# Macaron layer on eight cores: first weight piece loaded between tokens 1 and 2, gate products of two row tiles first, maxima further ahead of the scores

## The chip, the cores and the metric

The kernel runs on the 8 cores of one Trainium2 chip. Each core computes the whole layer for one of the 8 sequences of the batch, with the same weights, and no core waits for another. The metric is the device time of the slowest core in microseconds (us).

## What is computed

```python
x = x + 0.5 * ffn(layernorm(x))          # x: 8 x 512 x 512, fp32; one 512 x 512 per core
x = x + attention(layernorm(x))          # 16 query heads, 4 key/value heads, head size 32, rotation, softmax
x = x + 0.5 * ffn(layernorm(x))
def ffn(x):
    h = silu(x @ w_gate) * (x @ w_up)    # 512 x 2048 each
    return keep_2_largest_of_4(h) @ w_down
```

Both ffn calls use the same weights. All products are fp32 in effect: each operand is split into a high and a low part, and three products (high by high, high by low, low by high) are added.

## The kernel before

**Weights.** Each weight matrix comes in pieces of 128 x 1024 values (512 KB). `load_piece` on SyncE (line 490) puts piece n into one of four stage slots; ScalarE's `high_piece` (line 582) copies its rounded high part out; the low part, stage minus high, is made by `low_piece`, on VectorE (line 693) for pieces 1 and 3 and on GpSimd (line 513) for all others. Of the first block pieces 0 and 1 are the gate weights, 2 and 3 the up weights, each piece holding half of the contraction.

**Opening.** The 512 tokens lie in four tiles of 128. Each goes through `tile_stats` on VectorE (lines 698 and 700), `inverse_deviation` on GpSimd (lines 523 to 529, two tiles at a time), `tile_norm`, which here runs on VectorE (line 704), `turn` on TensorE (four transposes, line 883), `turned_high` on ScalarE (line 586) and `turned_low` on VectorE (line 710). `keep_warm` (line 872) issues products of zeros that nothing reads. SyncE issues the four tiles, the identity, pieces 0 to 3, the two rotation tables, and then each further piece once its slot is free.

**Feed-forward.** `ffn` on TensorE goes over 4 blocks u and 4 row tiles r; `gate_up` makes 12 gate and 12 up products of 512 columns per row tile (line 907). For (u, r) = (0, 0) it works in two halves of 256 columns, each of which needs only half of the turned tokens. ScalarE's silu (line 615) and VectorE's product (line 767) take the result.

**Mixer.** The attention part is a list of steps, `MIXER`, that every engine walks through, each doing its share of a step. `FIRST_STEPS` is a table written by hand; `mixer_order` makes the rest. `("max", m)` computes scores with queries as rows only to find their maxima (VectorE, line 826); `max_split` and `max_turn` turn these into rows; `("scores", s)` computes scores with keys as rows (lines 960 and 969), `("subtract", s)` takes the maxima off (line 1057), ScalarE takes the exponential (line 677); `value` and `sum` multiply by the values and by ones (line 1073). `("project", p)` projects queries of chunk p - 3 for p from 4 on; `("rotate", p)` rotates them, on GpSimd in three operations (lines 336 to 342), and `("split", p)` parts them into high (ScalarE, line 658) and low (GpSimd, line 357). Maxima 0 to 7 are of chunk 0, 8 to 15 of chunk 1, and so on; maxima of chunk 1 need split 4, those of chunk 2 need split 5. `PAIR_OF` gives each such step one of three pairs of PSUM banks (a fourth during maxima 4 to 8), the one whose last user is oldest. Where a max step stands just before a scores step, TensorE issues their products in turns (`BESIDE`), on different rows of the array. `normalise` sets off transposes on VectorE (lines 841 and 847) once a chunk's sums are done.

Of the kernel before, what the change touches and what calls it, by code (L numbers as in the profile page):

```python
# [28 lines left out]
def macaron_layer(nc, ident_dram, cos_dram, sin_dram, x_in, weights, x_out):  # L29
# [39 lines left out]
    WARM_UP = 20  # L69
    WARM_BETWEEN = {1: 4, 3: 8}  # L70
# [3 lines left out]
    with ctx:  # L74
# [284 lines left out]
        def wait_split(eng, p):  # L359
# [12 lines left out]
                       ("scores", 1), ("subtract", 1), ("max", 6), ("scores", 2), ("subtract", 2), ("max", 7),  # L372
                       ("scores", 3), ("subtract", 3), ("split", 4), ("max_split", 1), ("max", 8), ("max_turn", 1),
# [9 lines left out]
        def mixer_order():  # L383
            found = list(FIRST_STEPS)
            scores = len([step for step, _ in found if step == "scores"])
            maxima = len([step for step, _ in found if step == "max"])

            def add_maxima():
                nonlocal maxima
                if maxima < MAX_STEPS:  # L390
                    found.append(("max", maxima))
                    maxima += 1

            def add_scores(wanted, with_maxima):
                nonlocal scores
                if scores <= wanted:
                    if with_maxima:
                        add_maxima()
                    found.append(("scores", scores))
                    found.append(("subtract", scores))  # L400
                    scores += 1
                elif with_maxima:
                    add_maxima()

            for j in range(UNITS):
                g, kt = divmod(j, TILES)
                wanted = last_scores(min(j + 1, UNITS - 1))
                turns = kt == TILES - 1 and g < CHUNKS - 1
                if turns:
                    add_maxima()  # L410
                    found += [("max_turn", g + 2), ("sum", j)]
                if g == 0 and not turns:
                    add_maxima()
                else:
                    add_scores(wanted, not turns)
                found.append(("value", j))
                if turns:
                    found.append(("normalise", g))
                add_scores(wanted, True)
                if not turns:  # L420
                    found.append(("sum", j))
                if kt == 0 and g > 0:
                    found.append(("o_split", g - 1))
                if j == 0:
                    found += [("split", 5), ("project", 6), ("rotate", 6)]
                if j == 2:
                    found.append(("split", 6))
                if j in SPLIT_W_AT:
                    found.append(("split_w", SPLIT_W_AT[j]))
                if kt == TILES - 2 and g < CHUNKS - 1:  # L430
                    assert maxima >= (g + 2) * 2 * TILES
                    found.append(("max_split", g + 2))
# [49 lines left out]
        def _(sync):  # L482
# [10 lines left out]
            for t in range(TILES):  # L493
                sync.dma_start(x[:, t, :], tile(x_in, t)).then_inc(x_loaded[t], 16)
            sync.dma_start(ident[:], ident_dram).then_inc(ident_loaded, 16)
            for n in range(SLOTS):
                load_piece(n)
            for table, dram in ((cos, cos_dram), (sin, sin_dram)):
                sync.dma_start(table[:], dram).then_inc(tables_loaded, 16)
            for n in range(SLOTS, PIECES):  # L500
                load_piece(n)
# [7 lines left out]
        def _(pool):  # L509
# [40 lines left out]
            for t in range(0, TILES, 2):  # L550
                inverse_deviation(0, t, 2)
            for n in SPLITS_BEFORE:
                low_piece(n)
# [24 lines left out]
        def _(act):  # L578
# [111 lines left out]
        def _(dve):  # L690
# [97 lines left out]
            for t in range(TILES):  # L788
                dve.wait_ge(x_loaded[t], 16)
                tile_stats(0, t)  # L790
            for t in range(TILES):
                tile_norm(0, t)
            for t in range(TILES):
                turned_low(0, t)
                if t == 1:
                    low_piece(1)
# [68 lines left out]
        def _(pe):  # L865
# [20 lines left out]
            def gate_up(f, u, r):  # L886
# [95 lines left out]
            for t in range(TILES):  # L982
                turn(0, t)
                keep_warm(WARM_BETWEEN.get(t, 0))
# [160 lines left out]
```

## Time and profile before

| | us |
|---|---|
| median of 3 runs (lowest, highest) | 423.31 (423.14, 423.79) |
| the profiled execution's own time | 422.81 |
| its span, slowest core (core 3) | 421.0 |
| spans of cores 0, 1, 2, 4, 5, 6, 7 | 418.1, 416.6, 415.7, 420.7, 420.4, 418.7, 418.6 |

| core | 0 | 1 | 2 | 3 | 4 | 5 | 6 | 7 |
|---|---|---|---|---|---|---|---|---|
| granted TensorE clock, mean | 0.988 | 0.992 | 0.996 | 0.980 | 0.980 | 0.984 | 0.988 | 0.988 |

On core 3 TensorE is busy 398.7 us (95% of the span), its weight loads 298.5, VectorE 224.9, GpSimd 180.1, ScalarE 169.4. A busy TensorE is not one at full speed: the granted clock tells whether the same product takes its usual time or twice that. An engine's row in the timeline ends with the idle time just before it and with what ended that. All times below are from the start of the span of core 3.

### The profile page before, as it was taken

The numbers are of one execution on the slowest core, as the hardware profiler recorded it, in microseconds if no ns is written. First come the engines' busy times: TensorE is split into PE (matmuls) and PEld (weight loads), VectorE is DVE, ScalarE is ACT, GpSimd is POOL, SyncE is SP. The second block draws the span as 40 slices with busy tenths as digits, with TensorE's granted clock in tenths as the row PEclk, the third lists the DMA queues.
The fourth block names the chain that finished last, engine by engine and source line by source line (L and its number), as shares of the span: only waits on it lengthen the run. The fifth ranks groups of instructions, "written<-read, shape, count | busy, mean of one in ns | idle before, by whom it ended". The sixth has DMA issues, their size and how long they took to land.

```text
span 421.0 us, 5581 instructions; the slowest of 8 cores (415.7 to 421.0 us)
## 1 busy us (share of the span) xinstructions
PE 398.7 (95%) x2208; PEld 298.5 (71%) x2208; DVE 224.9 (53%) x330; ACT 169.4 (40%) x227; POOL 180.1 (43%) x142
## 2 busy tenths in 40 slices
PE   7999999999999999879989888989999999999996
PEld 6888788888888787755334333569887888888884
DVE  4613929629139966334756550262168394463493
ACT  1644460560452251333455556443626416304311
POOL 3485095590463542314824242020933917604032
PEclk9999999999999996869999999999999999999999
DMA  8945045151141000000111130000440632300002
GB/s 223 280 156 196 2 135 166 56 186 61 50 160 41 0 2 0 0 2 0 52 51 51 51 102 2 0 2 2 145 154 2 202 97 101 100 2 1 0 2 100
DMA packets 9242, 30.84 MB, mean 73 GB/s; under 512 B 1024, under 2 KB 1152, under 8 KB 9216
## 3 DMA queue, kind: packets, MB, share of 16 engines
q1 hardware_dynamic: 9216, 30.48, 22.9%
q8 instruction: 18, 0.29, 0.3%
q14 instruction: 8, 0.07, 0.1%
HBM read 29.43 MB, written 1.05 MB: 72 GB/s over the span
## 4 chain that ended last, share of the span: by engine, by line
PE 72%; DVE 18%; ACT 5%; DMA 2%; issue 1%; POOL 1%; SPq 0%; POOLq 0%
PE banks L907 36%; PE banks L915 13%; PE banks L960 7%; PE banks L1073 5%; DVE neg_max L826 4%; PE banks L1018 4%; PE banks L969 2%; PE banks L974 2%; DMA stage<-weights 2%; DVE first L725 1%; DVE top L726 1%; PE banks L1000 1%; DVE mag L728 1%; DVE keep L747 1%; ACT probs L677 1%
## 5 line engine op out<-in xcount | busy, mean ns | idle before, releaser
L513 POOL TENSOR_TENSOR w<-stage,w 128x1024 fp32r<-128x1024 f32 x26 | 64.8, 2514 | 46.3 <-ACT w L582 46.3
L907 PE MATMUL banks<-xt_hi,w 128*128 128x512 f32 (+1 forms) x304 | 83.5, 358 | 1.0 <-DVE xt_lo L710 0.9
L907 PE MATMUL banks<-xt_hi,wb 128*128 128x512 f32 x256 | 80.0, 390 | 0.9 <-DVE h L767 0.9
L767 DVE TENSOR_TENSOR h<-h,banks 128x512 f32<-128x512 f32 x32 | 22.0, 686 | 97.4 <-ACT h L615 97.4
L615 ACT ACTIVATE h<-banks 128x512 f32<-128x512 f32 x32 | 19.1, 597 | 119.4 <-PE banks L907 119.4
L907 PEld LDWEIGHTS banks<-xt_hi,w 128*128 128x128 f32 x304 | 54.4, 189 | 10.4 <-DVE xt_lo L710 1.6
L826 DVE TENSOR_REDUCE neg_max<-banks 128x2 f32<-128x1024 f32 x32 | 38.9, 1222 | 33.2 <-PE banks L960 33.1
L907 PEld LDWEIGHTS banks<-xt_hi,wb 128*128 128x128 f32 x256 | 48.1, 188 | 11.8 <-DVE h L767 1.7
L907 PE MATMUL banks<-xt_lo,w 128*128 128x512 f32 (+1 forms) x152 | 54.0, 356 | 0.0
L907 PE MATMUL banks<-xt_lo,wb 128*128 128x512 f32 x128 | 49.8, 389 | 0.0
L513 POOL TENSOR_TENSOR odd<-stage,odd 128x1024 fp32r<-128x1024 f32 x8 | 21.4, 2697 | 59.0 <-ACT odd L582 59.0
L915 PE MATMUL banks<-odd 128*128 128x512 f32 x192 | 45.3, 392 | 1.3 <-POOL odd L540 1.3
L677 ACT ACTIVATE probs<-banks 128x1024 f32<-128x1024 f32 x32 | 32.6, 1024 | 33.2 <-PE banks L1057 33.1
L915 PE MATMUL banks<-w,odd 128*128 128x512 f32 x192 | 44.2, 389 | 0.0
L915 PEld LDWEIGHTS banks<-odd 128*128 128x128 f32 x192 | 35.4, 188 | 10.5 <-POOL odd L540 3.5
L513 POOL TENSOR_TENSOR wb<-stage,wb 128x1024 fp32r<-128x1024 f32 x17 | 40.3, 2397 | 5.9 <-ACT wb L582 5.9
L915 PEld LDWEIGHTS banks<-w,odd 128*128 128x128 f32 x192 | 36.0, 188 | 7.5
L960 PE MATMUL banks<-wb 32*128 32x512 f32 x192 | 31.9, 441 | 8.9 <-DVE neg_max L826 4.0
L960 PEld LDWEIGHTS banks<-wb 32*128 32x128 f32 x192 | 17.9, 195 | 28.8 <-issue 26.5
L582 ACT ACTIVATE w<-stage 128x1024 fp32r<-128x1024 f32 x28 | 28.7, 1054 | 9.2 <-DMA stage<-weights 9.2
L907 PEld LDWEIGHTS banks<-xt_lo,w 128*128 128x128 f32 x152 | 28.7, 189 | 4.0
L969 PE MATMUL banks<-wb 32*128 32x512 f32 x192 | 29.9, 424 | 0.0
(112 smaller groups left out, 544.6 us busy)
## 6 DMA issues: line engine op xcount, KB each, us to landing
stage<-weights SPq DMA_DIRECT2D x53, 512.0 KB, 3.5
residual<-tokens SPq DMA_DIRECT2D x4, 256.0 KB, 3.8
out<-residual SPq DMA_DIRECT2D x4, 256.0 KB, 2.1
cos<-cosines SPq DMA_DIRECT2D x1, 256.0 KB, 9.1
sin<-sines SPq DMA_DIRECT2D x1, 256.0 KB, 10.4
ident<-identity SPq DMA_DIRECT2D x1, 64.0 KB, 5.3
```

Of the source, the lines that this page charges most:

```text
L513: pool.tensor_tensor(piece_home(n, 1), stage[:, n % SLOTS, :], piece_home(n, 0).bitcast(FP32), ALU.subtract).then_inc(w_lo_by_pool, 1)
L582: act.activation(piece_home(n, 0), stage[:, n % SLOTS, :], ACT.Copy).then_inc(w_hi_done, 1)
L615: act.activation(h[u % 2][:, r, :], gu[:, r % 2, 0, :], ACT.Silu).then_inc(silu_done, 1)
L677: act.activation(probs[:, unit % RING, 2 * pair:2 * pair + 2, :], pair_banks(pair_of(step, index)), ACT.Exp, scale=SCALE).then_inc(exp_don ...
L767: dve.tensor_tensor(h[u % 2][:, r, :], h[u % 2][:, r, :], gu[:, r % 2, 1, :], ALU.mult).then_inc(h_done, 1)
L826: dve.tensor_reduce(neg_max[:, g % 2, t, 2 * pair:2 * pair + 2], pair_banks(pair_of(step, index)), AX.X, ALU.max, negate=True).then_inc(ma ...
L907: last = nc.tensor.matmul(gu[:, r % 2, kind, at], w[a][:, k, r, :], xt[b][:, k, at], start=k == 0 and n == 0, stop=k == KC - 1 and n == 2)
L915: last = nc.tensor.matmul(y[:, t, :], hs[a][:, r, at], w[b], start=u == 0 and r == 0 and n == 0, stop=u == LAST and r == R - 1 and n == 2)
L960: last = nc.tensor.matmul(pair_banks(pair_of("max", m))[:, i, :], q_parts[a][rows, g, t * P:(t + 1) * P], k_parts[b][rows, :], start=n == ...
L969: nc.tensor.matmul(pair_banks(pair_of("scores", s))[:, i, :], k_parts[a][rows, kt * P:(kt + 1) * P], q_parts[b][rows, g, :], start=n == 0, ...
L1018: last = nc.tensor.matmul(banks[:, bank, begin:end], w[a][:, k, columns], xt[b][:, k, begin:end], start=k == 0 and n == 0, stop=k == KC - ...
L1073: last = nc.tensor.matmul(banks[rows, bank, :], left, probs[:, index % RING, i, :], start=kt == 0, stop=kt == TILES - 1)
```

## The change

The opening is written in another order, the mixer's list is made by other rules, and the amounts of `keep_warm` change. No operation of the computation is added or removed.

```diff
-    WARM_UP = 20
-    WARM_BETWEEN = {1: 4, 3: 8}
+    WARM_UP = 15
+    WARM_BETWEEN = 12
...
-                       ("scores", 1), ("subtract", 1), ("max", 6), ("scores", 2), ("subtract", 2), ("max", 7),
-                       ("scores", 3), ("subtract", 3), ("split", 4), ("max_split", 1), ("max", 8), ("max_turn", 1),
+                       ("scores", 1), ("subtract", 1), ("split", 4), ("max", 6), ("scores", 2), ("subtract", 2), ("max", 7),
+                       ("scores", 3), ("subtract", 3), ("max_split", 1), ("max", 8), ("max_turn", 1),
...
             for j in range(UNITS):
                 g, kt = divmod(j, TILES)
...
+                if g == 0 and kt < TILES - 1:
...
+                else:
+                    splits = kt == TILES - 2 and g < CHUNKS - 1
+                    if splits:
+                        found.append(("max_split", g + 2))
+                    add_scores()
+                    if splits:
+                        found.append(("max_turn", g + 2))
+                    found.append(("value", j))
+                    add_scores()
                     found.append(("sum", j))
+                    if kt == TILES - 1 and g < CHUNKS - 1:
+                        found.append(("normalise", g))
...
                 if j == 0:
-                    found += [("split", 5), ("project", 6), ("rotate", 6)]
+                    found.append(("split", 5))
                 if j == 2:
+                    found += [("project", 6), ("rotate", 6)]
+                if j == 3:
                     found.append(("split", 6))
...
+            load_tile(0)
+            load_tile(1)
             sync.dma_start(ident[:], ident_dram).then_inc(ident_loaded, 16)
-            for n in range(SLOTS):
+            load_piece(0)
+            load_tile(2)
+            load_tile(3)
+            for n in range(1, PIECES):
                 load_piece(n)
-            for table, dram in ((cos, cos_dram), (sin, sin_dram)):
-                sync.dma_start(table[:], dram).then_inc(tables_loaded, 16)
-            for n in range(SLOTS, PIECES):
-                load_piece(n)
+                if n == 2 * SLOTS:
+                    for table, dram in ((cos, cos_dram), (sin, sin_dram)):
+                        sync.dma_start(table[:], dram).then_inc(tables_loaded, 16)
...
-            for t in range(0, TILES, 2):
-                inverse_deviation(0, t, 2)
-            for n in SPLITS_BEFORE:
-                low_piece(n)
+            inverse_deviation(0, 0, 2)
+            low_piece(0)
+            inverse_deviation(0, 2, 2)
+            low_piece(2)
...
             high_piece(0)
-            for t in range(TILES):
+            for t in range(2):
                 turned_high(0, t)
-                if t == 1:
-                    high_piece(1)
-            for n in SPLITS_BEFORE[2:]:
-                high_piece(n)
+            high_piece(1)
+            for t in range(2, TILES):
+                tile_norm(0, t)
+            for t in range(2, TILES):
+                turned_high(0, t)
+            high_piece(2)
+            high_piece(3)
...
-                begun = f == 1 and u == 0 and r < 2
-                halves = 2 if begun or (u, r) == (0, 0) else 1
-                order = [(kind, half) for kind in range(2) for half in range(1 if begun else 0, halves)]
-                for kind, half in order:
+                if u == 0 and r < 2:
+                    order = [(1, 0, 1)] if f == 0 else [(0, 1, 2), (1, 1, 2)]
+                else:
+                    order = [(0, 0, 1), (1, 0, 1)]
+                for kind, half, halves in order:
...
-            for t in range(TILES):
-                turn(0, t)
-                keep_warm(WARM_BETWEEN.get(t, 0))
+            turn(0, 0)
+            turn(0, 1)
+            keep_warm(WARM_BETWEEN)
+            gate_up_part(0, 0, 0, 0, 0, 2)
+            turn(0, 2)
+            turn(0, 3)
+            gate_up_part(0, 0, 1, 0, 0, 2)
+            gate_up_part(0, 0, 0, 0, 1, 2)
+            gate_up_part(0, 0, 1, 0, 1, 2)
```

So tiles 2 and 3 are now normalised by ScalarE, the gate products of row tiles 0 and 1 come in halves of 256 columns ahead of all up products, and the up products of both have 512 columns. In the generated part of the mixer, maxima run two steps further ahead of the scores for chunks 1 to 3, `max_split` and `max_turn` of a chunk stand one unit earlier, projection 6 stands two units later, and every pair of a maximum and scores is followed by a `value` or a `sum`.

VectorE in the opening, before (`moments` and `stats` are the layer norm's, `h` the normalised tokens, `xt_lo` the turned ones, `w` the low half of a piece):

```order
L698 BN_STATS stats<-residual 128x6 [waits x_loaded2]
L700 BN_AGGR moments<-stats 128x2 [waits stats_read]
L698 BN_STATS stats<-residual 128x6 [waits x_loaded3]
L700 BN_AGGR moments<-stats 128x2 [waits stats_read]
L704 TENSOR_SCALAR h<-residual,moments,rstd 128x512 [waits rstd_done] x4
L710 TENSOR_TENSOR xt_lo<-banks,xt_hi 128x4x128 [waits xt_hi_done] x2
L693 TENSOR_TENSOR w<-stage,w 128x1024 [waits w_hi_done]
L710 TENSOR_TENSOR xt_lo<-banks,xt_hi 128x4x128 [waits xt_hi_done] x2
L693 TENSOR_TENSOR w<-stage,w 128x1024 [waits w_hi_done]
```

and now:

```order
L721 TENSOR_SCALAR h<-residual,moments,rstd 128x512 [waits rstd_done] x2
L727 TENSOR_TENSOR xt_lo<-banks,xt_hi 128x4x128 [waits xt_hi_done] x2
L715 BN_STATS stats<-residual 128x6 [waits x_loaded2]
L717 BN_AGGR moments<-stats 128x2 [waits stats_read]
L715 BN_STATS stats<-residual 128x6 [waits x_loaded3]
L717 BN_AGGR moments<-stats 128x2 [waits stats_read]
L710 TENSOR_TENSOR w<-stage,w 128x1024 [waits w_hi_done]
L727 TENSOR_TENSOR xt_lo<-banks,xt_hi 128x4x128 [waits xt_hi_done] x2
L710 TENSOR_TENSOR w<-stage,w 128x1024 [waits w_hi_done]
```

The statistics of tiles 2 and 3 moved behind the turned low parts of tiles 0 and 1, with the low half of piece 1 right behind them.

ScalarE in the mixer around split 4 (`probs` is an exponential, `wb<-h` the high half of a split, `wb<-banks` the turned maxima, `h<-banks` a projection), before:

```order
L650 ACTIVATE mag<-banks 128x512 [waits projected_v]
L677 ACTIVATE probs<-banks 128x1024 [waits scores_done] x4
L658 ACTIVATE wb<-h 128x512 [waits rotated_by_pool]
L668 ACTIVATE wb<-banks 64x512 [waits max_turned]
L653 ACTIVATE h<-banks 128x512 [waits projected]
L677 ACTIVATE probs<-banks 128x1024 [waits scores_done] x2
```

and now:

```order
L667 ACTIVATE mag<-banks 128x512 [waits projected_v]
L694 ACTIVATE probs<-banks 128x1024 [waits scores_done] x2
L675 ACTIVATE wb<-h 128x512 [waits rotated_by_pool]
L694 ACTIVATE probs<-banks 128x1024 [waits scores_done] x2
L685 ACTIVATE wb<-banks 64x512 [waits max_turned]
L670 ACTIVATE h<-banks 128x512 [waits projected]
```

The split's copy moved ahead of two of the four exponentials.

## Rows read from the trace of the kernel before

**Rows 1.** Stretches of core 3: stretch, length, busy PE, PEld, DVE, ACT, POOL, clock, DMA.
```profile
160.00:165.00 5.00, 4.53 (x26) 3.84 (x26) 3.47 (x6) 0.42 (x1) 2.18 (x3) 0.70 0.00 0
...
180.10:183.20 3.10, 0.08 (x4) 0.07 (x2) 1.40 (x3) 1.54 (x2) 1.26 (x1) 0.88 0.00 0
183.20:190.20 7.00, 7.00 (x26) 5.07 (x26) 1.22 (x1) 0.59 (x1) 0.00 (x0) 0.57 0.00 0
190.20:269.00 78.80, 71.78 (x639) 30.27 (x642) 36.30 (x42) 41.62 (x47) 31.93 (x20) 1.00 0.13 41
```
**Rows 2.** Waits of TensorE, 145 to 300 us: who waited for whom, total, times, longest.
```profile
PE banks L960 <- DVE neg_max L826: 4.0, 12, 1.2
PE banks L960 <- POOL wb L357: 3.0, 1, 3.0
PE banks L1073 <- ACT probs L677: 1.5, 2, 1.1
...
PE banks L1033 <- DVE mag L838: 1.3, 1, 1.3
```
**Rows 3.** Timeline of ScalarE in the opening: start, us, instruction, idle before and releaser.
```profile
9.83 1.06 ACT L582 ACTIVATE w<-stage 128x1024 fp32r<-128x1024 f32 x1 [7.81 <-DMA stage<-weights]
...
11.75 1.06 ACT L582 ACTIVATE w<-stage 128x1024 fp32r<-128x1024 f32 x1
...
20.80 0.60 ACT L615 ACTIVATE h<-banks 128x512 f32<-128x512 f32 x1 [3.71 <-PE banks L907]
...
26.26 0.60 ACT L615 ACTIVATE h<-banks 128x512 f32<-128x512 f32 x1 [2.97 <-PE banks L907]
```
**Rows 4.** Timeline of VectorE in the opening.
```profile
3.67 0.69 DVE L698 BATCH_NORM_STATS2 stats<-residual 128x6 f32<-128x512 f32 x1 [3.67 <-DMA residual<-tokens]
...
8.40 0.97 DVE L704 TENSOR_SCALAR h<-residual,moments,rstd 128x512 f32<-128x512 f32 x2
...
11.41 1.29 DVE L710 TENSOR_TENSOR xt_lo<-banks,xt_hi 128x512 fp32r<-128x512 f32 x2 [0.29 <-ACT xt_hi L586]
12.84 1.62 DVE L693 TENSOR_TENSOR w<-stage,w 128x1024 fp32r<-128x1024 f32 x1
```
**Rows 5.** Timeline of GpSimd in the opening.
```profile
5.53 0.19 POOL L523 TENSOR_TENSOR shifted<-moments,eps 128x2 f32<-128x2 f32 x1 [3.97 <-DVE moments L700]
...
6.73 0.20 POOL L529 TENSOR_TENSOR offset<-minus_mean,rstd 128x2 f32<-128x2 f32 x1 [0.17 <-POOL rstd L526]
...
10.97 2.42 POOL L513 TENSOR_TENSOR w<-stage,w 128x1024 fp32r<-128x1024 f32 x1 [0.25 <-ACT w L582]
```
**Rows 6.** Timeline of TensorE in the opening.
```profile
9.06 1.06 PE L883 MATMUL banks<-ident,h 128*128 128x128 f32 x8 [1.20 <-DVE h L704]
```
**Rows 7.** DMA issued by SyncE in 2.5 to 2.7 us: count, size, us to landing.
```profile
ident<-identity SPq DMA_DIRECT2D x1, 64.0 KB, 5.3
```
**Rows 8.** Normalising by ScalarE (line 591): count, ns min/median/max.
```profile
L591 ACT ACTIVATE h<-residual,offset,rstd x8: 802/814/817, 145.3 to 286.0; 128x512 f32<-128x512 f32 x8
```
**Rows 9.** Timeline of ScalarE and of GpSimd around split 4.
```profile
176.63 1.96 ACT L677 ACTIVATE probs<-banks 128x1024 f32<-128x1024 f32 x2 [1.48 <-PE banks L1057]
179.06 2.14 ACT L677 ACTIVATE probs<-banks 128x1024 f32<-128x1024 f32 x2 [0.46 <-PE banks L1057]
181.10 0.62 ACT L658 ACTIVATE wb<-h 128x512 fp32r<-128x512 f32 x1
...
176.87 1.27 POOL L342 TENSOR_TENSOR h<-h 128x512 f32<-128x512 f32 x1
181.80 1.26 POOL L357 TENSOR_TENSOR wb<-h,wb 128x512 fp32r<-128x512 f32 x1 [3.65 <-ACT wb L658]
```
**Rows 10.** Timeline of TensorE later in the mixer: one max, one max_turn, two scores side by side.
```profile
206.64 0.97 PE L960 MATMUL banks<-wb 32*128 32x512 f32 x6
207.54 0.66 PE L1033 MATMUL banks<-ident,mag 128*128 128x128 f32 x4
...
253.73 1.00 PE L969 MATMUL banks<-wb 32*128 32x512 f32 x12
```

More of the change, by code:

```diff
@@ L392, in add_maxima, with add_scores @@
                     maxima += 1
-            def add_scores(wanted, with_maxima):
+            def add_scores():
                 nonlocal scores
[L396 to L400, printed above, removed]
+                if scores < SCORE_STEPS:
+                    add_maxima()
+                    found.extend((("scores", scores), ("subtract", scores)))
@@ L401, in add_scores @@
                     scores += 1
-                elif with_maxima:
-                    add_maxima()
             for j in range(UNITS):
                 g, kt = divmod(j, TILES)
[L407 to L413, printed above, removed]
-                else:
-                    add_scores(wanted, not turns)
@@ L416, in mixer_order @@
[L416 to L420, printed above, removed]
+                if g == 0 and kt < TILES - 1:
+                    if kt == 0:
+                        add_maxima()
+                    else:
+                        add_scores()
+                    if kt == TILES - 2:
+                        found.append(("max_split", 2))
+                    found.append(("value", j))
+                    if kt == 0:
+                        add_scores()
+                    else:
+                        add_maxima()
+                    if kt == TILES - 2:
+                        found.append(("max_turn", 2))
+                    found.append(("sum", j))
+                    if kt != 1:
+                        add_maxima()
+                else:
+                    splits = kt == TILES - 2 and g < CHUNKS - 1
+                    if splits:
+                        found.append(("max_split", g + 2))
+                    add_scores()
+                    if splits:
+                        found.append(("max_turn", g + 2))
+                    found.append(("value", j))
+                    add_scores()
@@ L429, in mixer_order @@
                     found.append(("split_w", SPLIT_W_AT[j]))
-                if kt == TILES - 2 and g < CHUNKS - 1:
-                    assert maxima >= (g + 2) * 2 * TILES
-                    found.append(("max_split", g + 2))
             assert scores == SCORE_STEPS and maxima == MAX_STEPS
@@ L491, in load_piece, with load_tile @@
                                ).then_inc(stage_loaded[n % SLOTS], 16)
-            for t in range(TILES):
+            def load_tile(t):
                 sync.dma_start(x[:, t, :], tile(x_in, t)).then_inc(x_loaded[t], 16)
+            load_tile(0)
+            load_tile(1)
             sync.dma_start(ident[:], ident_dram).then_inc(ident_loaded, 16)
-            for n in range(SLOTS):
+            load_piece(0)
+            load_tile(2)
+            load_tile(3)
+            for n in range(1, PIECES):
                 load_piece(n)
-            for table, dram in ((cos, cos_dram), (sin, sin_dram)):
-                sync.dma_start(table[:], dram).then_inc(tables_loaded, 16)
-            for n in range(SLOTS, PIECES):
-                load_piece(n)
+                if n == 2 * SLOTS:
+                    for table, dram in ((cos, cos_dram), (sin, sin_dram)):
+                        sync.dma_start(table[:], dram).then_inc(tables_loaded, 16)
             for t in range(TILES):
@@ L786, in ffn, with first_stats @@
                 masked_low(f, LAST, 1)
-            for t in range(TILES):
+            def first_stats(t):
                 dve.wait_ge(x_loaded[t], 16)
                 tile_stats(0, t)
-            for t in range(TILES):
+            for t in range(2):
+                first_stats(t)
+            for t in range(2):
                 tile_norm(0, t)
-            for t in range(TILES):
+            for t in range(2):
                 turned_low(0, t)
-                if t == 1:
-                    low_piece(1)
+            for t in range(2, TILES):
+                first_stats(t)
+            low_piece(1)
+            for t in range(2, TILES):
+                turned_low(0, t)
             low_piece(3)
@@ L888, in gate_up @@
                 wait(pe, h_done, step_count(f, u, r) - 2)
-                begun = f == 1 and u == 0 and r < 2
-                halves = 2 if begun or (u, r) == (0, 0) else 1
-                order = [(kind, half) for kind in range(2) for half in range(1 if begun else 0, halves)]
-                for kind, half in order:
+                if u == 0 and r < 2:
+                    order = [(1, 0, 1)] if f == 0 else [(0, 1, 2), (1, 1, 2)]
+                else:
+                    order = [(0, 0, 1), (1, 0, 1)]
+                for kind, half, halves in order:
                     last = gate_up_part(f, u, r, kind, half, halves)
@@ L981, in _ @@
             pe.wait_ge(ident_loaded, 16)
-            for t in range(TILES):
-                turn(0, t)
-                keep_warm(WARM_BETWEEN.get(t, 0))
+            turn(0, 0)
[7 more added lines that the diff above has]
+            gate_up_part(0, 0, 1, 0, 1, 2)
             ffn(0)
```

## The prediction, made blind

> **What bounds the kernel now.** The page's first two parts come first: TensorE is busy 95% of the span, so time comes off only where it stands still, where it runs at half clock, or where its products are delayed by other engines. Then the stretches show where that is. In [rows 1] the reader is to see two kinds of loss: 3.10 us at 180.1 in which TensorE does 0.08 us of work, and the 7.00 us behind it in which it is fully busy at a granted clock of 0.57, that is mostly at 1.2 GHz and not at 2.4. From 190.2 to 269.0 the clock is whole and TensorE idles 78.80 - 71.78 = 7.0 us. The table of waits names the releasers [rows 2]: 3.0 us once for the low half of split 4 on GpSimd, 4.0 us in 12 waits for maxima on VectorE (up to 1.2 each), 1.5 us for exponentials, 1.3 for the maxima's split. Last, the timelines of the opening, since the change rewrites it: row tile 0 is done when the silu begins at 20.80, row tile 1 at 26.26 [rows 3], and 24 products of 512 columns lie between, 0.2275 us each; one of 256 columns is taken as half, 0.12.
>
> **The opening, step by step.** I follow core 3. Two tiles' statistics begin at 3.67 [rows 4] and end just before GpSimd starts at 5.53, 1.7 us in all; nothing changes there. GpSimd needs 5.53 to 6.93 for the deviations [rows 5]. VectorE then normalises tiles 0 and 1 (0.97) at 6.6 to 7.6, as soon as the deviation itself is there, no longer behind two more statistics at 8.40, and the eight transposes (1.06, [rows 6]) end at about 8.3. Piece 0 is now fourth in the queue with 1.11 MB moved by its end, as much as when the identity landed: 2.57 + 5.3 = 7.9 [rows 7], against 9.8 before [rows 3]. ScalarE: high half and two turned tiles take 11.75 - 9.83 = 1.9 us [rows 3], so 7.9 to 8.95 and to 9.9. GpSimd: low half 8.95 to 11.4 (2.42). VectorE: turned low parts (1.29) 9.5 to 10.8, statistics of tiles 2 and 3 (1.70) to 12.5. Piece 1 lands when it did, at or before 11.75 [rows 3]; its high half is ready by 12.3 to 12.8, so its low half starts on VectorE at 12.5 or soon after.
>
> Here two engines meet. At 12.84 VectorE's low half began while GpSimd's ran until 13.39, and took 1.62 us, ending 1.07 after the other [rows 4, 5]: I read that as the two standing in each other's way, 1.07 alone. So VectorE takes 12.5 to 13.6, GpSimd's second deviation group (1.4 us) 13.6 to 15.0, the norms of tiles 2 and 3 on ScalarE (0.81 each, [rows 8]) end at 16.6, the transposes at 17.0. TensorE meanwhile makes six gate products at 11.4, six at 13.6, and waits. From 17.0 it has 36 products of 256 columns (4.3) and 24 of 512 (5.5): row tile 1 is done at 26.8, against 26.2 now. The up weights do not hold it: high halves until 19.6, GpSimd's low half until 21.0, VectorE's until 22.1, wanted at 21.3 and 22.7. That cover is 0.3 and 0.6 us thick, and gone if the halves come later. Net **+0.6**. Were GpSimd not held up, it would be -0.4. The next pieces are issued at 11.4 and 13.6, earlier than before; the rotation tables come behind piece 8 and are wanted only in the mixer; dropping five warm products removes no work that anything waits for.
>
> And the clock. Between 12.1, when the first six products end, and 17.0 TensorE works 1.8 of 4.9 us (six products and eight transposes). In 160 to 165 it was busy 4.53 of 5 us and the clock fell to 0.70 on the average [rows 1], so sparse work lets it fall. The price is half of each stretch at 1.2 GHz with work to do. The nearest row is 7.00 us at 0.57, 6.0 us at half clock. I take a fall that covers 2.2 us of work, **+1.1**; ends 0 and 3.0. The Trainium skill puts it otherwise ("TensorE: Matmul & The Clock Gate", section "HAM oscillation"): the clock is lost over idle gaps of TensorE, and gaps are to be kept short. By it the opening, whose gaps are 1.5 us, would stay at 2.4 GHz and cost +0.6; the row at 160, with hardly any idle time, speaks against an idle gap being needed.
>
> **Split 4.** The rotation is done at 178.14, but the high copy waits on ScalarE behind the exponentials of 179.06 to 181.20 [rows 9]. Ahead of those it runs right behind the first two (end 178.6), until 179.2; the low half (1.26) until 180.5; max 8 begins at 180.55 and not at 183.16: **-2.6** (ends -3.0, if all of the wait goes, and -2.0). The two delayed exponentials end at the same 181.2, and scores 4, the first to want their banks, comes 4 us later.
>
> **The clock behind it.** Max 8 (0.90 until the next begins), the turn (at most 0.66, [rows 10]) and project 5 (12 products of 0.2275 and some start-up, 2.9) with 0.25 us of waiting for the maxima's split take 4.7 us at full clock, from 183.16 to 190.19 they took 7.0: **-2.3**, if the short wait of 0.45 us that stays does not let the clock fall (ends 0 and -2.4).
>
> **The rest of the mixer.** The work is the same, 18 maxima beside scores and 5 alone behind project 5 in both orders. Of the 7.0 idle us these go [rows 2]: 1.2 twice, where two such pairs followed each other without a value step between; 1.3 in front of the last max_turn; 1.1 in front of value 12. The other ten waits for maxima share 4.0 - 2.4 = 1.6 us, 0.16 each, and nine like them stay, 1.5 us. New ones come. VectorE now does its three normalise operations in front of a maximum that the next scores wait for, for chunks 0 and 1: I take 1.0 us each, near the longest wait of that kind (1.2). Project 6's shuffle stands in front of max 18: 0.65, half of the same. With 0.3 in front of value 0 (0.4 before, what is left of the 1.5) that makes 4.4 in place of 7.0. But scores 25 and 26 no longer run side by side (12 products in 1.00, [rows 10]; 6 take 0.90), so one scores step with its subtraction, 1.1 us, comes back: **-1.5**. Unknown here is the order's effect on ScalarE, where split 5's copy now stands ahead of exponential 6; I find it ready at 192.5 and wanted at 192.6, so ends +1.0 and -3.0.
>
> **Sum.** +0.6 + 1.1 - 2.6 - 2.3 - 1.5 = -4.7, from the profiled execution's own 422.81 to 418.1; the median of the runs stood 0.5 above that, so 418.6, and I give 418.5. Cores with less half clock gain less but are 2 to 5 us shorter, so core 3's kind stays the slowest.
>
> **Rivals.**
> (a) The opening is free: the clock holds there, or GpSimd isn't held up. Then -6.4 to -6.8 in all, 416.5. For it speaks the short gap; against it the row at 160. This is also where the skill's rule leads: 422.81 + 0.6 - 6.4 + 0.5 = 417.5. Chance 0.22.
> (b) The clock falls in the mixer all the same, since the stretch of max 8 and the turn stays thin. Then 418.5 + 2.3 = 420.8. Chance 0.1.
> (c) The new order only exchanges waits behind 190: VectorE's normalise or ScalarE's early split hold TensorE as long as the old waits did. 418.5 + 1.5 = 420.0. Chance 0.1.
> (d) Slower: the clock, lost in the opening, stays at half through the gate and up products from 17.0 on, because waits for turned tokens and low halves keep them thin. All 9.8 us of them would take twice as long: 423.3 + 0.6 + 9.8 - 6.4 = 427.3. It decides from 11.8 us of half clock over work on, half of which outweighs the mixer's 6.4 less 0.6. The longest stretch near half clock that shows is 6.0 us of 7.00. Chance 0.05.
> (e) The change doesn't do what it says: max 8 still waits as long, as another operand comes last. VectorE's maxima are ready at 181.6 only, which max 8 doesn't need and the turn behind it does. Inside (b); no chance of its own.
> (f) More comes off than I see, under 415.5. Chance 0.05.
>
> **How the numbers follow.** The forecast has 0.48, over 417.3 to 420.0 by the ends of the clock's price in the opening; (a) 0.22, (b) 0.1, (c) 0.1, (d) 0.05, (f) 0.05. The range reaches down into (a), to 415.8, and up over (b), to 421.2. A measurement of this kernel tells about 0.2%, 0.8 us, from no change. Faster has all but (d) and the upper edge of (b) and (c): 0.92; within 0.2% 0.03; slower 0.05.
>
> **What would show it.** Of the slowest core: the wait of max 8 for the low half near 0.5 us and project 5 at clock 1.0 about 5 us earlier relative to project 4; the silu of row tile 1 at 27 to 28.5 and a clock below 1 between 13 and 22; TensorE's idle time behind project 5 near 4.3 us. Wrong would be: the silu of row tile 1 before 26.3; a half-clock stretch behind max 8; a wait for exponentials above 1 us in chunk 0. A time above 422 would refute the account as a whole.

## The result, and the profile after

The changed kernel takes 419.31 us (median), against 423.47 for the kernel before on the same chip: a ratio of 0.9896, 95% interval 0.9877 to 0.9916. It is faster by 1.0%, where 418.5 was forecast. (Some executions of this program, of before and after alike, are disturbed and take some 4 to 11% longer; the ratios and their intervals leave them out, the medians do not.) The profiled execution took 419.57 us, its slowest core, 1, has a span of 417.8, and all that follows is read there unless another core is named.

The span and the cores' clocks come first. In the page's slices of TensorE and its granted clock, the reader is to see, counting the slices from 1, that one dip is left in the mixer (slice 17) and that there is a new one in slices 2 and 3, with TensorE busy for only half of slice 2.

```profile
PE   8599999999999989989989899989999999999996
...
PEclk9789999999999999699999999999999999999999
```

The stretches of core 1 (columns as in [rows 1]) put numbers to it.

```profile
10.00:17.00 7.00, 2.96 (x15) 2.21 (x14) 3.94 (x7) 3.08 (x4) 4.01 (x4) 0.95 0.78 269
17.00:24.00 7.00, 6.54 (x35) 6.25 (x34) 2.33 (x3) 5.56 (x7) 2.30 (x3) 0.56 0.34 94
182.10:184.90 2.80, 2.39 (x30) 1.57 (x30) 2.72 (x3) 2.69 (x4) 1.64 (x2) 1.00 0.00 0
184.90:189.90 5.00, 4.87 (x34) 3.58 (x36) 2.11 (x4) 1.73 (x3) 0.00 (x0) 1.00 0.01 3
189.90:269.00 79.10, 75.14 (x649) 32.70 (x642) 37.30 (x46) 41.11 (x48) 31.91 (x20) 1.00 0.13 41
```

**The mixer gained.** The 3.10 us of standing still and the 7.00 at a clock of 0.57 [rows 1] are gone: in front of max 8 TensorE waits 0.40 us, and max 8, the turn and project 5 run at clock 1.00. From max 8's start to the next max they now take 189.28 - 184.85 = 4.4 us, and took 7.0. Project 5 now ends 17.5 us behind the start of project 4 (171.81), and ended 22.5 us behind it (167.69 on core 3). After it TensorE idles 79.10 - 75.14 = 3.96 us, and idled 7.0. Three rows of TensorE's timeline bound the stretch from max 8 to the next max:

```profile
184.85 0.96 PE L984 MATMUL banks<-wb 32*128 32x512 f32 x6 [0.40 <-POOL wb L357]
...
186.36 0.47 PE L1048 MATMUL banks<-xt_hi,w 128*128 128x512 f32 x1
...
189.28 0.49 PE L984 MATMUL banks<-wb 32*128 32x512 f32 x2
```

The table of TensorE's waits from 145 to 300 us stands against [rows 2]: maxima 3.3 us in 11 waits with the longest 0.7 instead of 4.0 in 12 with 1.2; the low half of a split 0.6 for 3.0; exponentials ahead of a value step 0.4 for 1.5; the maxima's split, 1.3, is not in it any more.

```profile
PE banks L984 <- DVE neg_max L849: 3.3, 11, 0.7
...
PE banks L984 <- POOL wb L357: 0.6, 2, 0.4
PE banks L1103 <- ACT probs L694: 0.4, 1, 0.4
```

Around split 4 (compare [rows 9]) ScalarE's high copy stands at 182.78, between the exponentials, and GpSimd's low half follows it from 183.47 to 184.75; max 8 starts at 184.85.

```profile
180.92 1.96 ACT L694 ACTIVATE probs<-banks 128x1024 f32<-128x1024 f32 x2 [1.45 <-PE banks L1087]
182.78 0.62 ACT L675 ACTIVATE wb<-h 128x512 fp32r<-128x512 f32 x1
183.36 2.16 ACT L694 ACTIVATE probs<-banks 128x1024 f32<-128x1024 f32 x2
```

**The opening lost.** The silu of row tile 1, at 26.26 in [rows 3], begins at 31.54 here. ScalarE's timeline shows piece 0 used at 10.79, on the core where before it was used at 9.78, and two gaps behind it:

```profile
10.79 1.06 ACT L596 ACTIVATE w<-stage 128x1024 fp32r<-128x1024 f32 x1 [8.77 <-DMA stage<-weights]
11.76 1.06 ACT L600 ACTIVATE xt_hi<-banks 128x512 fp32r<-128x512 f32 x2
13.37 1.06 ACT L596 ACTIVATE w<-stage 128x1024 fp32r<-128x1024 f32 x1 [0.55 <-DMA stage<-weights]
17.67 1.52 ACT L605 ACTIVATE h<-residual,offset,rstd 128x512 f32<-128x512 f32 x2 [3.24 <-POOL offset L543]
...
31.54 0.60 ACT L629 ACTIVATE h<-banks 128x512 f32<-128x512 f32 x1 [0.23 <-PE banks L931]
```

On GpSimd the first operation of the second deviation group takes 1.08 us where the same one took 0.19 at 5.86. It ends at 16.43, and VectorE's low half of piece 1 ends at 16.37:

```profile
11.93 2.36 POOL L527 TENSOR_TENSOR w<-stage,w 128x1024 fp32r<-128x1024 f32 x1 [4.39 <-ACT w L596]
15.35 1.08 POOL L537 TENSOR_TENSOR shifted<-moments,eps 128x2 f32<-128x2 f32 x1 [1.06 <-DVE moments L717]
```

```profile
13.57 0.68 DVE L715 BATCH_NORM_STATS2 stats<-residual 128x6 f32<-128x512 f32 x1
...
15.18 1.19 DVE L710 TENSOR_TENSOR w<-stage,w 128x1024 fp32r<-128x1024 f32 x1
```

And TensorE stands still between its few products. The transposes of tiles 2 and 3 take 1.97 us, where the first eight took 1.07, and a pair of 256-column products 0.63 us at 20.73 and 0.40 at 23.24: half clock from 16.3 to 23.2.

```profile
8.45 3.00 PE L895 MATMUL banks<-wb 128*128 128x512 f32 x12
14.43 0.35 PE L931 MATMUL banks<-xt_hi,w 128*128 128x256 f32 x1 [2.98 <-POOL w L527]
...
16.43 0.58 PE L931 MATMUL banks<-xt_hi,w 128*128 128x256 f32 x1 [1.06 <-DVE w L710]
...
18.54 1.97 PE L906 MATMUL banks<-ident,h 128*128 128x128 f32 x8 [0.46 <-ACT h L605]
20.16 0.56 PE L931 MATMUL banks<-xt_hi,w 128*128 128x256 f32 x1
...
20.73 0.63 PE L931 MATMUL banks<-xt_hi,w 128*128 128x256 f32 x2
...
23.24 0.40 PE L931 MATMUL banks<-xt_hi,w 128*128 128x256 f32 x2
```

The other cores differ in when piece 0 comes: its high half starts at 7.31 to 11.43 us over the eight cores (9.64 to 10.84 before). Two of them, cores 0 and 4:

```profile
7.31 1.06 ACT L596 ACTIVATE w<-stage 128x1024 fp32r<-128x1024 f32 x1 [5.29 <-DMA stage<-weights]
...
11.43 1.06 ACT L596 ACTIVATE w<-stage 128x1024 fp32r<-128x1024 f32 x1 [9.41 <-DMA stage<-weights]
```

### The profile page after: what moved, and what is told of

It is laid out like the page before. It is cut to its first block, busy times and chain, and to the rows that moved or that the text cites. A ratio compares the mean times of both kernels' runs of the same rounds, so it can differ in the third digit from the quotient of the medians.

```text
span 417.8 us, 5571 instructions; the slowest of 8 cores (411.3 to 417.8 us)
## 1 busy us (share of the span) xinstructions
PE 397.2 (95%) x2203; PEld 298.2 (71%) x2203; DVE 222.4 (53%) x328; ACT 170.6 (41%) x229; POOL 180.4 (43%) x142
## 3 DMA queue, kind: packets, MB, share of 16 engines
q1 hardware_dynamic: 9216, 30.48, 23.2%
## 4 chain that ended last, share of the span: by engine, by line
PE 71%; DVE 17%; ACT 4%; POOL 3%; DMA 2%; issue 2%; SPq 0%; POOLq 0%
PE banks L931 37%; PE banks L939 13%; PE banks L984 5%; PE banks L1103 5%; PE banks L1048 3%; DVE neg_max L849 3%; PE banks L993 2%; DMA stage<-weights 2%; PE banks L998 2%; DVE first L742 1%; PE banks L906 1%; DVE top L743 1%; DVE mag L745 1%; DVE keep L764 1%; DVE h L771 1%
## 5 line engine op out<-in xcount | busy, mean ns | idle before, releaser
L931 PE MATMUL banks<-xt_hi,w 128*128 128x512 f32 (+1 forms) x304 | 85.1, 363 | 4.8 <-POOL w L527 3.0
L931 PEld LDWEIGHTS banks<-xt_hi,w 128*128 128x128 f32 x304 | 55.9, 195 | 13.8 <-DVE xt_lo L727 4.5
L931 PE MATMUL banks<-xt_lo,w 128*128 128x512 f32 (+1 forms) x152 | 54.9, 361 | 0.0
L694 ACT ACTIVATE probs<-banks 128x1024 f32<-128x1024 f32 x32 | 32.6, 1022 | 28.8 <-PE banks L1087 28.7
L984 PE MATMUL banks<-wb 32*128 32x512 f32 x192 | 30.1, 427 | 6.2 <-DVE neg_max L849 3.3
L596 ACT ACTIVATE w<-stage 128x1024 fp32r<-128x1024 f32 x28 | 28.5, 1052 | 10.8 <-DMA stage<-weights 10.8
L931 PEld LDWEIGHTS banks<-xt_lo,w 128*128 128x128 f32 x152 | 29.7, 195 | 4.0
L993 PE MATMUL banks<-wb 32*128 32x512 f32 x192 | 30.7, 422 | 0.0
```

What stands on the lines that cost most here:

```text
L596: act.activation(piece_home(n, 0), stage[:, n % SLOTS, :], ACT.Copy).then_inc(w_hi_done, 1)
L694: act.activation(probs[:, unit % RING, 2 * pair:2 * pair + 2, :], pair_banks(pair_of(step, index)), ACT.Exp, scale=SCALE).then_inc(exp_don ...
L931: last = nc.tensor.matmul(gu[:, r % 2, kind, at], w[a][:, k, r, :], xt[b][:, k, at], start=k == 0 and n == 0, stop=k == KC - 1 and n == 2)
L984: last = nc.tensor.matmul(pair_banks(pair_of("max", m))[:, i, :], q_parts[a][rows, g, t * P:(t + 1) * P], k_parts[b][rows, :], start=n == ...
L993: nc.tensor.matmul(pair_banks(pair_of("scores", s))[:, i, :], k_parts[a][rows, kt * P:(kt + 1) * P], q_parts[b][rows, g, :], start=n == 0, ...
```

## The experiments

Two theories stood at the start: the three effects (split 4, maxima further ahead, opening) add up, the opening as a loss; or one of them is nothing and another twice its size. Medians of before were 423.98, 423.98 and 424.01 in the three sets.

**Mixer only.** The mixer's list and planner of the change; everything ahead of the first unit as before (the diff is against the changed kernel, as wherever the text starts from it).

```diff
-            load_piece(0)
-            load_tile(2)
...
+            for t in range(TILES):
+                sync.dma_start(x[:, t, :], tile(x_in, t)).then_inc(x_loaded[t], 16)
...
```

> The mixer's list of the change, the opening of before. Theory (the mixer gives 6.4 us, the opening takes back what is missing): 423.4 - 6.4 = 417.0, with the wait of max 8 for split 4 near 0.45 us and no half clock behind it. Rival (the two parts work on each other, by the time at which each core enters the mixer, and the mixer gives only the 4.2 us of the whole change): 419.3.

Measured 416.23, ratio 0.9813 (0.9791 to 0.9836): -7.75, more than the 6.4 of my theory; the rival is out. The waits of its slowest core are those of the changed kernel's mixer, maxima 3.3 in 11 and the split 0.6 in 2. Run again in the third set:

> The mixer of the change with the opening of before, again, beside the gates-first opening on the same chip. Theory (opening of before costs the changed mixer nothing): 416.2 within 0.8.

Measured 416.43, ratio 0.9807 (0.9787 to 0.9827), -7.6. The mixer of the change is worth 7.7 us, more than the whole change, and the opening takes back some 3.

**Opening only.** The opening of the change with the mixer of before.

> The opening of the change, the mixer's list of before. Theory, from the changed kernel's trace, where row tile 1 of the slowest core is done 5 us later than before and the clock is at half on every core from 14.4 to 16.5 us on: slower by 2.5 to 5, so 426 to 428.5. Rival (the prediction's sum for the opening, +1.7): 425.1.

Measured 426.37, ratio 1.0071 (1.0043 to 1.0098): +2.4 by the medians, +3.0 by the ratio, as my theory had it. The opening of the change is slower by itself, and the rival's 425.1 lies below the interval. Its trace parts two things that come together in the changed kernel's. Piece 0's high half starts at 7.70 to 8.76 us on all eight cores, earlier than on any core before, so a late piece 0 is not what this run paid for. The clock falls in the opening on five cores; row tile 1's silu begins at 27.1 to 27.8 on the three that keep it and at 28.0 to 29.9 on those five. -7.75 + 2.4 = -5.4 and with +3.0 -4.7, against -4.2 for the whole: they add up within the intervals.

**Split 4 only.** One step of the list moves.

```diff
-   ("scores", 1), ("subtract", 1), ("max", 6), ...
-   ("scores", 3), ("subtract", 3), ("split", 4), ("max_split", 1), ("max", 8), ...
+   ("scores", 1), ("subtract", 1), ("split", 4), ("max", 6), ...
+   ("scores", 3), ("subtract", 3), ("max_split", 1), ("max", 8), ...
```

> Of the whole change only split 4 stands two scores steps earlier. Theory: the stall gives 2.6 and the clock behind it 2.3, so 423.4 - 4.9 = 418.5; the waits behind project 5 stay at 6.8 us. Rival (the clock falls there all the same): 420.8.

Measured 418.65, ratio 0.9873 (0.985 to 0.9896): -5.3, near the 418.5 of my theory. This one line gives more than the whole change does (4.2, or 4.4 by the ratio).

**Ahead only.** The planner of the change, split 4 where it was.

> Of the whole change only the generated part of the mixer's list, split 4 stays late. Theory: 1.5 off, so 421.9, with the stall of 3.0 us and the half clock behind it as before, and TensorE's waits for maxima, splits and exponentials behind project 5 down from 6.8 to about 4.4. Rival (the new order only exchanges waits): 423.4.

Measured 422.03, ratio 0.995 (0.9933 to 0.9966): -1.95, as my theory had it (421.9), and the rival's 423.4 lies outside. And -5.3 - 1.95 = -7.3, near the -7.7 of the mixer. The table of waits of its core 1 keeps the wait for split 4 and has the short maxima of the change:

```profile
PE banks L969 <- POOL wb L357: 3.2, 2, 3.0
PE banks L969 <- DVE neg_max L835: 3.0, 9, 0.7
```

The clock behind the stall tells the same in the pages' clock rows: in split 4 only one slice is down to 6, in ahead only three slices, 16 to 18, are at 7. With the stall the half clock behind it stays, without it it goes. Every core shows it: in the profiled executions of the three kernels that keep the late split (before, opening only, ahead only) each of the 24 cores enters a half-clock stretch between 179 and 186 us, and in those of the eleven others none of the 88 cores does so from 170 us to its last 2 us.

```profile
PEclk9999999999999999699999999999999999999999
```

```profile
PEclk9999999999999997779999999999999999999999
```

**Piece 0 behind the tiles.** The changed kernel, with its fourth transfer moved two places back.

```diff
-            load_piece(0)
             load_tile(2)
             load_tile(3)
+            load_piece(0)
```

> The changed kernel, with piece 0 issued behind tiles 2 and 3 again. In the changed kernel's trace piece 0 landed between 7.3 and 11.4 us on the 8 cores, and the cores where it was last were the slowest of the opening. Theory (on those it shares its time with the tiles behind it and gains nothing by its place): piece 0 lands at 9.6 to 10.9 on all cores as before, and the time is 419.3 or up to 1 less. Rival (its place in the queue is what the opening's order needs): 1.5 to 2 us slower, 421.

Measured 421.1, ratio 0.9931 (0.9911 to 0.995). My theory was wrong here and the rival right: given the rest of the new opening, the early transfer is worth 1.8 us (1.5 by the ratios). Piece 0's high half now starts at 10.06 to 10.68 on all eight cores, the norms at 16.95 to 17.56, and the silu of row tile 1 at 30.35 to 30.90. All eight cores run 6.8 us of the opening at half clock, where in the changed kernel five of them have 3.4, so part of the 1.8 is the clock's.

**The opening's holes filled.** The changed kernel, with more products on cleared operands: 20 instead of 12 ahead of the first gates, 5 between the first two groups of six, 4 and 2 at the turns of tiles 2 and 3, the later ones in another bank.

```diff
-    WARM_BETWEEN = 12
+    WARM_BETWEEN = 20
...
+                    if (f, u, r, kind, half, k) == (0, 0, 0, 0, 0, KC // 2):
+                        keep_warm(5, 3)
...
+            keep_warm(4, 3)
             turn(0, 2)
+            keep_warm(2, 3)
             turn(0, 3)
```

> The changed kernel, with products of zeros in TensorE's gaps of the opening: 20 in place of 12 behind the first two tiles, 5 between the first and the second six gate products, 4 and 2 ahead of the turns of tiles 2 and 3. Theory (the clock costs 1.5 to 2.5 us of the opening's loss): the clock stays at 1.0 on most cores until 30 us, and the time is 1 to 2 us less, 417.3 to 418.3. Rival (the late data cost it all): 419.3 or more, since the fillers themselves can stand in the way by up to 2 us.

Measured 418.82, ratio 0.9883 (0.9866 to 0.9899). The granted clock of the first 30 us is 1.00 on all eight cores, and the transposes take their 0.60 us for four. But the silu of row tile 1 still begins at 27.76 to 29.23. So the clock can be held, but the kernel gains at most 0.5 us by it, inside the intervals: less than the 1 to 2 of my theory, and not the loss of the rival. Whether the fillers cost what the clock gives or the clock costs this kernel little is not separated by this run.

**Only the order of the transfers.** Mixer of the change, opening of before, but piece 0 ahead of tiles 2 and 3.

```diff
-            for t in range(TILES):
+            for t in range(2):
                 sync.dma_start(x[:, t, :], tile(x_in, t)).then_inc(x_loaded[t], 16)
...
+            load_piece(0)
+            load_tile(2)
+            load_tile(3)
```

> The changed mixer list, the opening of before in every engine but SyncE: piece 0 is issued ahead of tiles 2 and 3. Theory (the transfers in flight share their engines, so what stands behind piece 0 lands later and piece 0 itself not reliably earlier): tiles 2 and 3 land up to 2 us later, and the time is 0.5 to 2 us above the 416.2 of the mixer list alone. Rival: same or faster.

Measured 418.88, ratio 0.9882 (0.987 to 0.9895), 2.7 above the mixer alone and above my range of 0.5 to 2. VectorE's timeline (core 2, its slowest) has the reason: tiles 2 and 3 land later, and the norms of tiles 0 and 1 stand behind their statistics, 3 us later than in [rows 4]. The clock falls too, on all eight cores (3.4 us at half on six of them, 6.8 on two), and on none in the mixer alone; how the 2.7 divide was not tried.

```profile
9.78 0.69 DVE L713 BATCH_NORM_STATS2 stats<-residual 128x6 f32<-128x512 f32 x1 [3.49 <-DMA residual<-tokens]
...
11.40 0.97 DVE L719 TENSOR_SCALAR h<-residual,moments,rstd 128x512 f32<-128x512 f32 x2
```

**Statistics ahead.** The changed kernel, with the statistics, deviations and norms of tiles 2 and 3 ahead of the work on piece 0 and 1 that they stood behind.

```diff
             inverse_deviation(0, 0, 2)
-            low_piece(0)
             inverse_deviation(0, 2, 2)
+            low_piece(0)
...
+            turn(0, 2)
+            turn(0, 3)
             gate_up_part(0, 0, 0, 0, 0, 2)
-            turn(0, 2)
-            turn(0, 3)
```

> The whole change, but VectorE takes the statistics of tiles 2 and 3 ahead of the turned low parts of tiles 0 and 1, GpSimd both groups of deviations ahead of piece 0's low half, ScalarE the norms of tiles 2 and 3 ahead of piece 1's high half, and TensorE turns tiles 2 and 3 ahead of the first gate products. Theory (the opening is late because the deviations of tiles 2 and 3 stand behind piece 0's low half and beside VectorE's low half of piece 1, and TensorE's clock falls in the holes that this leaves): the deviation group takes under 0.6 us to its root, the two tiles are turned by 15, row tile 1 is done at 26 to 28 on the mean of the cores instead of 29.5, the clock stays whole on most cores, and the time is 416.5 to 417.5. Rival (the late landing of piece 0, 7.3 to 11.4 us over the cores, sets the opening whatever the order behind it): row tile 1 stays at 29 to 30 and the time within 0.8 us of the changed kernel's, 418.6 to 420.

> The changed kernel itself beside the three others of this set on one chip. Theory: 419.3 within 0.8, a ratio of 0.988 to 0.992. Rival (its time depends on when piece 0 lands, and so on the chip): over 0.8 us away from 419.3.

Measured 0.9852 (0.9824 to 0.9879, from three executions), that is 417.7, beside 0.9879 (0.9853 to 0.9904), 418.9, for the changed kernel in the same set, which so repeats within the 0.8 us that were allowed. The deviation group is not held up any more (its first operation takes 0.19 us at 12.12 on core 1), and row tile 1 is done at 26.2 to 28.8, 27.7 on the mean. But six of the eight cores fall to half clock all the same, and the time lies just above my 416.5 to 417.5, with intervals that overlap: the order of these steps is perhaps 1 us of the opening's loss, and not all of it.

**Gate halves first.** Mixer of the change, opening of before, TensorE taking the gate halves of both row tiles ahead of their ups, which follow in their usual order.

```diff
+            for half in range(2):
+                for r in range(2):
+                    gate_up_part(0, 0, r, 0, half, 2)
```

> The changed mixer list, the opening of before in every engine but TensorE: its gate products of row tiles 0 and 1 come in halves first and the up products after them, as in the change. Theory (what the change's opening wanted is right, and its price is the order of the data): from 13.6 us on TensorE has 48 products of 256 columns and 24 of 512 without the waits of 1.4 us, so row tile 1 is done at 24.8 and not at 26.2 and the time is 416.2 - 1.4 = 414.8. Rival (the up pieces or something else holds row tile 1 as before): 416.2.

> The mixer of the change with the opening of before, gate halves of both row tiles ahead of the ups, again. Theory (the gate halves first gain the stall of row tile 0 on the up weights): 0.6 to 1.2 below the mixer-only kernel of this set, intervals apart. Rival (row tile 1 is done no earlier, 26.5 on the mean of the cores against 26.9 in the first looks, and the 0.9 us between them were the chip's): within 0.4 of it.

Measured 415.33, ratio 0.9796 (0.9784 to 0.9809), and again 415.48, ratio 0.9807 (0.9784 to 0.9831). Both medians are 0.9 below those of the mixer alone, but the second ratio equals that one's, so this gain is not settled. Row tile 1 came at 26.5 and 26.0 on the mean of the cores and not at the 24.8 that I had named; what held it was not followed up. It is the best median of all, some 4 us under the changed kernel.

Ten runs, the result's own among them, have the mixer of the change and differ in the opening alone. Set beside one another, with the start of row tile 1's silu, mean over the eight cores of the profiled execution (a time in brackets is the run's ratio times 424.0):

```
opening                            silu of row tile 1   time
gates first, second run                  26.0           415.5
gates first, first run                   26.5           415.3
before's, first run                      26.9           416.2
before's, second run                     27.0           416.4
change's, statistics ahead               27.7          (417.7)
change's, second set                     28.4          (418.9)
change's, holes filled                   28.4           418.8
change's                                 29.5           419.3
before's, piece 0 ahead of tiles         29.9           418.9
change's, piece 0 behind tiles           30.6           421.1
```

With one exception (the order of the transfers alone) the times follow the openings: what row tile 1 loses on the mean of the cores, the kernel roughly loses at its end. The silu's times are each of one execution, though, and the kernel's are over several.

## Why the prediction was right, and where not

**The number.** 418.5 against 419.3, inside the range, and by two misses of opposite sign: the opening cost about 3 instead of 1.7, and the mixer gave 7.7 instead of 6.4.

**Split 4 and the clock behind it.** The mechanism held to the row. The wait in front of max 8 is 0.40 (0.45 forecast), max 8 to the next max 4.4 us (4.7), no half clock behind it, and project 5 ends 5.0 us earlier relative to project 4 (about 5). -4.9 was forecast, the step alone measures -5.3. Ahead only shows the link: where the stall stays, the half clock stays. Rival (b) is out.

**The rest of the mixer.** -1.5 was forecast, ahead only measures -1.95, with an interval that holds both. The waits named as going (1.2 twice, 1.3, 1.1) went. What was over-priced are the new ones: I put 2.0 us on the two normalise steps and 0.65 on project 6's shuffle, but no wait for maxima is longer than 0.7 now (the one at 210.62 is 0.53), and all 11 make 3.3 us, where 9 times 0.16 and the new ones would have made 4.1. TensorE's idle time behind project 5 is 3.96, a little under the 4.3 that was named. Rival (c) is out.

**The opening: the steps that failed.** The sign that was named, the silu of row tile 1 at 27 to 28.5 on the slowest core, was missed: it stands at 31.54. The chain of steps held, but two of its sizes did not. The chain is seen by itself in the second execution of the changed kernel, where core 0 used piece 0 at 7.91 (7.9 forecast) and kept a clock of 1.00: its norms end at 14.80 + 1.52 = 16.3 (16.6 forecast) and its silu begins at 27.08 (26.8). The slowest core of that execution, core 4, stands behind it:

```profile
7.91 1.06 ACT L596 ACTIVATE w<-stage 128x1024 fp32r<-128x1024 f32 x1 [5.89 <-DMA stage<-weights]
...
14.80 1.52 ACT L605 ACTIVATE h<-residual,offset,rstd 128x512 f32<-128x512 f32 x2 [2.59 <-POOL offset L543]
...
27.08 0.60 ACT L629 ACTIVATE h<-banks 128x512 f32<-128x512 f32 x1 [0.23 <-PE banks L931]
```

```profile
9.71 1.06 ACT L596 ACTIVATE w<-stage 128x1024 fp32r<-128x1024 f32 x1 [7.70 <-DMA stage<-weights]
...
16.60 1.52 ACT L605 ACTIVATE h<-residual,offset,rstd 128x512 f32<-128x512 f32 x2 [2.77 <-POOL offset L543]
...
30.84 0.60 ACT L629 ACTIVATE h<-banks 128x512 f32<-128x512 f32 x1 [0.23 <-PE banks L931]
```

The first size is "Piece 0 is now fourth in the queue with 1.11 MB moved by its end, as much as when the identity landed: 2.57 + 5.3 = 7.9". One row of one core was carried over to eight. In the result's own execution it held on the best cores only (7.3 to 8.3 on three); on cores 1, 3 and 4 piece 0 came at 10.6 to 11.4, later than before. In the second execution it came at 7.8 to 9.7, in opening only at 7.7 to 8.8. The kernel's time is that of the slowest core, so this step should have been given a spread over the cores. The steps behind it were right in kind: on core 1 piece 0 is 2.9 us late, VectorE's low half of piece 1 2.7 (15.18 for 12.5), the end of the norms 2.6 (19.2 for 16.6), and the hold-up of GpSimd by VectorE, argued from one pair in [rows 4, 5], shows as 1.08 us for 0.19. The Trainium skill has it as a rule ("SBUF — State Buffer", section "SBUF: two separate sides"): a GpSimd operation that reads SBUF and a VectorE operation with two inputs there share a port pair that one of them holds whole, and the other blocks. The trace agrees: the two ends lie 0.06 us apart.

**The opening's clock.** This is the second size. The fall was forecast, and on all eight cores it came between 14.4 and 16.5 us. Its price was put at 1.1, for a fall over 2.2 us of work, with ends 0 and 3.0. On core 1 the fall covered 4.7 us of transposes and products (18.54 to 23.2). From the start of these transposes to row tile 1's silu it took 13.0 us, and on the core 0 above, at full clock from 15.67 on, 11.4: a price of 1.6. On the slowest cores of the second execution and of opening only, at half clock for 6.8 us, it took 13.4: a price of 2.0. Opening only weighs the two sizes: on its slowest core, 2, piece 0 was used at 8.66, 0.8 late, and the clock cost 2.0, and that kernel lost 2.4 to 3.0 all the same. So the clock's price was too low on the slowest core of each of the three executions, and the late piece 0 came on top by 0.8, 1.8 and 2.9 us. How these divide the whole kernel's +3 is not settled: a late row tile 1 on one core is not a loss of as much at its end (5 us late on core 1, 3 lost), and the fillers that hold the clock cost TensorE time themselves.

Rival (a), the opening free, is out: opening only is slower by 0.4 to 1.0%. By the Trainium skill's rule ("TensorE: Matmul & The Clock Gate", section "HAM oscillation") that the clock is lost over idle gaps, gaps of 1.5 us would have kept it. On core 1 the gap had grown to 2.98, which doesn't decide it. Core 6 does: its longest gap was 1.55 us, core 2's 1.40, and both fell at 16.2 to 16.3. So here short gaps with few products between them were enough, as the row at 160 had said, though not always: in the second execution cores 0 and 7 went through the same steps and kept the clock. Rival (d), half clock through all products, is out too: it came back at 18.7 to 23.2.

## What to carry to other kernels

Split a change into its parts before it is kept: here one moved step in the mixer was worth 5.3 us and the rewritten opening cost some 3, and the sum still looked like a gain. A transfer moved to the front of a queue takes its time from those behind it and can land at a different time on each core and in each execution, so price it by the slowest core, and look at who waits for the transfers that it passed. Where a stall is followed by half clock, count both: taking the stall away took the half clock too.

## What the runs showed of the hardware that I had not expected

The first weight transfer of 512 KB, issued fourth behind 576 KB, was used at 7.31 us on one core and 11.43 on another in the same execution. That spread belongs to the execution as much as to the place in the queue. In the five other profiled executions with this order of transfers it was used at 7.7 to 8.8 us over the cores (opening only), 7.5 to 9.3 (holes filled), 7.8 to 9.7 (second execution of the change), 7.1 to 9.7 (statistics ahead) and 7.3 to 11.3 (only the order of the transfers). Issued sixth, behind all four tiles, it was used at 10.06 to 10.68 in one execution and at 9.5 to 12.1 in the widest one (split 4 only). Where the spread comes from was not tried.

In the changed kernel's profiled execution the opening's clock was lost on all eight cores, at 14.4 to 16.5 us but not at one step: on core 3 ahead of its second six gate products, on core 6 ahead of the transposes. It came back at 18.7 to 23.2 us, after 3.4 us at half on five cores and 6.8 on the other three. In a second execution of the same kernel two cores did not lose it at all.
